# Later weights started by ScalarE in 34 pieces, and work placed anew at three seams of a four-stage block

## The edit

The loads of the weights of the last two stages leave SyncE's blocks 2 and 3; ScalarE starts them one at a time, after the exp of every odd unit from block 1 on. At the seam from attention to swiglu the split of swiglu's weights moves from the last block to the one before, and the router's pieces come two to five units later. At the seam from swiglu to rwkv the first exps stand ahead of the first gate, the k, v, r projections ahead of swiglu's last product, the recurrence ahead of swiglu's last moments. At the seam from rwkv to relu the router's exps and choice, the split of the second weights and the norm of block 1 change places, and rwkv's last norm and its addition move into the first block of the relu stage.

```diff
 # attention: sync
-            if b == 2:
-                load_last(sp)
-            if b == 3:
-                load_last_2(sp)
 # attention: gpsimd, body
-                if b == SEQS - 1 and u == 7:
+                if b == SEQS - 2 and u in (8, 10, 12, 14):
+                    sw.low_bits(pool, u // 2 - 4)
+                if b == SEQS - 1 and u == 12:
                     r.split_x(pool, 0, 0)
-                if b == SEQS - 1 and u == 9:
-                    sw.low_bits(pool)
 # attention: scalar, body
                 exps(b, u)
+                if b >= 1 and u % 2 == 1:
+                    later_loads(act, (b - 1) * HALF + u // 2)
...
-                if b == SEQS - 1 and u == 3:
+                if b == SEQS - 2 and u == 6:
+                    sw.high_bits(act)
+                if b == SEQS - 1 and u == 5:
                     r.normalize(act, 0, first=True)
-                if b == SEQS - 1 and u == 5:
+                if b == SEQS - 1 and u == 8:
                     r.move_xT(act, 0, 0)
-                if b == SEQS - 1 and u == 6:
-                    sw.high_bits(act)
-                if b == SEQS - 1 and u == 8:
+                if b == SEQS - 1 and u == 10:
                     r.exponents(act, 0)
-                if b == SEQS - 1 and u == 11:
+                if b == SEQS - 1 and u == 12:
                     r.normalize(act, 1)
-                if b == SEQS - 1 and u == 13:
+                if b == SEQS - 1 and u == 15:
                     r.move_coef(act, 0, 0)
 # attention: tensor, body: r.move_x from u == 5 to 7, r.take_logits from 7 to 9, r.move_parts from 13 to 14
 # relu experts: gpsimd and scalar, first block
+                if first and i == 5:
+                    before.last_add(pool)
+                if first and i == 3:
+                    before.last_apply(act)
 # rwkv: gpsimd
             if after == 1:
                 r.split_x(pool, 0, 0)
-            if after == 0:
                 r.norm.take_power(pool, 1)
         first.second_power(pool, 1)
-        before.last_power(pool)
         past(0, 0)
         past(0, 1)
+        before.last_power(pool)
         before.last_add(pool)
...
         norm_3.take_power(pool, SEQS - 1)
-        add(SEQS - 1)
+    def last_add(pool):     # the same addition, called in the relu stage
+    def last_apply(act):    # norm_3.apply of the last block, called in the relu stage
 # rwkv: scalar
     squares(b):
-                if b == SEQS - 2 and f == 0:
-                    r.exponents(act, 0)
+                if b == SEQS - 1 and f == 1:
+                    act.wait_ge(front.filled, 3)
+                    r.move_coef(act, 0, 0)
     body(b):
-            if after == 0:
-                act.wait_ge(front.filled, 3)
-                r.move_coef(act, 0, 0)
...
             if after == 0:
-                next_stage().second_high(act)
+                r.normalize(act, 1)
             gate_g(b)
...
             if after >= 2:
                 gate_r(b + 2)
+            if after == 1:
+                r.exponents(act, 0)
+                next_stage().second_high(act)
     at the start:
-        gate_r(0)
         act.wait_ge(decay_done, 3)
         distance(0, 0)
         distance(0, 1)
         for n in range(4):
             exponent(0, n)
+        gate_r(0)
+        first.move_xT(act, 1)
         before.last_apply(act)
-        first.move_xT(act, 1)
         gate_r(1)
         for b in range(SEQS):
             body(b)
-        r.normalize(act, 1)
-        apply_3(SEQS - 1)
 # rwkv: tensor
     body(b):
-            if after == 0:
-                r.move_parts(pe, 0)
             move_x1(b)
...
             if after == 1:
                 r.take_logits(pe, 0)
+            if after == 0:
+                r.move_parts(pe, 0)
             ffn(b)
     at the start:
         project_k(0)
-        before.last_down(pe)
         pe.wait_ge(before.hidden_done, before.hiddens)
         project_vr(0)
+        before.last_down(pe)
 # rwkv: vector
     body(b):
             if after == 1:
                 r.shift(dve, 0)
             if after == 0:
-                r.take_moments(dve, 1)
+                r.choose(dve, 0)
             add_ffn(b)
-            if after == 1:
-                r.choose(dve, 0)
...
+            if after == 1:
+                r.take_moments(dve, 1)
     at the start:
+        recurrence(0)
         before.last_moments(dve)
         first.take_moments(dve, 2)
-        recurrence(0)
         output(0)
 # kernel
-        def load_last(queue):
-            load(queue, items_1a, weights_1a)
-
-        def load_last_2(queue):
-            load(queue, items_1f, weights_1f)
+        later = [(item, weights_1a) for item in items_1a] + [(item, weights_1f) for item in items_1f]
+
+        def later_loads(queue, n):
+
+            for (dst, src), done in later[n:n + 1]:
+                queue.dma_start(dst, src).then_inc(done, 16)
```

More of the change, by code:

```diff
@@ L123, in attention_layer @@
                     weights_loaded, weights_count, constants, constants_count,
-                    fill_constants, load_first, load_next, load_last, load_last_2, sw):
+                    fill_constants, load_first, load_next, later_loads, sw):
     HEADS, D = 16, 8
@@ L575, in body @@
                     weigh(b - 1, UNITS - 2)
-                if b == SEQS - 1 and u == 5:
+                if b == SEQS - 1 and u == 7:
                     r.move_x(pe, 0, first=True)
-                if b == SEQS - 1 and u == 7:
+                if b == SEQS - 1 and u == 9:
                     r.take_logits(pe, 0)
-                if b == SEQS - 1 and u == 13:
+                if b == SEQS - 1 and u == 14:
                     r.move_parts(pe, 0)
@@ L961, in high_bits, with low_bits @@
         high_bits(act, self.weights, self.high, self.high_done)
-    def low_bits(self, pool):
-        low_bits(pool, self.weights, self.high, self.low, self.high_done, self.low_done)
+    def low_bits(self, pool, i):
+        n = list(self.high)[i]
+        low_bits(pool, self.weights, {n: self.high[n]}, self.low, self.high_done, self.low_done, before=i)
 def swiglu_experts_layer(nc, area, ctx, banks, x, x_added, minus_half, w, sw, before,
@@ L1819, in gpsimd @@
         norm_3.take_power(pool, SEQS - 1)
-        add(SEQS - 1)
+    def last_add(pool):
+        pool.wait_ge(yn_done, 4 * SEQS)
+        xs_ = x[:, bass.ds(4 * (SEQS - 1), TILES), :]
+        pool.tensor_tensor(xs_, xs_, yn[:, :, :], ALU.add).then_inc(x_added, 1)
+    def last_apply(act):
+        act.wait_ge(x_added, SEQS - 1)
+        norm_3.apply(act, SEQS - 1, lambda t: yn[:, t, :], lambda t: out3[(SEQS - 1) % 2][:, t, :])
     def scalar(act):
@@ L2144, in rwkv_layer @@
     return stage(sync=sync, gpsimd=gpsimd, scalar=scalar, tensor=tensor, vector=vector, nexts=nexts,
-                 tanh_g_done=tanh_g_done, out3_done=out3_done, x_added=x_added)
+                 last_add=last_add, last_apply=last_apply, tanh_g_done=tanh_g_done, out3_done=out3_done, x_added=x_added)
 INPUTS = ['L0_attn_x', 'L0_attn_W_qkv', 'L0_attn_W_proj', 'L0_attn_b_proj', 'L0_ffn_router', 'L0_ffn_experts_gate',
@@ L2302, in sandwich_kernel @@
                              w_qkv, w_proj, b_proj, weights_0a, 16 * len(items_0a), constants, 6, fill_constants,
-                             load_first, load_next, load_last, load_last_2, sw)
+                             load_first, load_next, later_loads, sw)
         experts = swiglu_experts_layer(nc, sw_area, ctx, banks, x, added[1], minus_half, w0, sw, at, prepare_rwkv,
```

## The computation

```python
x = x + LN(attention(LN(x)))     # causal in blocks of 128 tokens, 16 heads of 8
x = x + LN(swiglu_moe(LN(x)))    # 8 experts, top 2, and a shared one
x = x + LN(rwkv(LN(x)))          # 8 x 256 in the reference's shapes; wkv is a scan in time
x = x + LN(relu_moe(LN(x)))      # 15 experts, top 3, and a shared one

# rwkv, cut:
k, v, sr = xk @ Wk.T, xv @ Wv.T, sigmoid(xr @ Wr.T)
x = x + (sr * wkv(decay, first, k, v)) @ Wo.T
kf = square(relu(xk2 @ Wk_ffn.T))
x = x + sigmoid(xr2 @ Wr_ffn.T) * (kf @ Wv_ffn.T)

# an expert layer, cut:
probs = softmax(x @ router); coef = top-k of probs, other experts 0
out = shared(x) + sum over e of coef[:, e] * expert_e(x)
```

## Where the time went without the edit

| what | before |
|---|---|
| time, median of 3 runs | 884.6 us (879.15 to 887.02) |
| the profiled execution: own time, span | 880.19 us, 878.5 us |
| TensorE matmul busy | 703.7 us (80%) |
| VectorE busy | 676.3 us (77%) |
| ScalarE busy | 472.1 us (54%) |
| GpSimd busy | 464.5 us (53%) |
| mean granted TensorE clock, share of full | 0.922 |
| chain that ended last, by engine | PE 35%, DVE 25%, POOL 11%, issue 11%, SPq 8%, ACT 6%, DMA 3% |
| in that chain, weight loads started by SyncE (SPq L2189) | 3.9% |

### One profiled run, no edit

The page is one execution under the profiler, slowest core; times in us unless marked ns, Lnnn a source line. Parts: engine busy times, 40 slices in busy tenths (PEclk is TensorE's granted clock), DMA queues, the critical chain, the costliest instruction groups (busy, mean ns, idle before and its releaser), DMA issues.

```text
span 878.5 us, 16090 instructions
## 1 busy us (share of the span) xinstructions
PE 703.7 (80%) x5728; PEld 522.5 (59%) x5728; DVE 676.3 (77%) x1802; ACT 472.1 (54%) x939; POOL 464.5 (53%) x487
## 2 busy tenths in 40 slices
PE   2576987868887598888858888876569999999995
PEld 1255765656666476776625545543447778777773
DVE  4565775848786498788778999998557988989874
ACT  4334554535546344544526666664355677776664
POOL 7434554535646465655743455554155666665554
PEclk9688998989998889999979999998688999999997
DMA  5415323632300111221100000000213355335450
GB/s 146 91 28 113 65 53 75 114 82 55 75 5 3 49 50 49 79 69 50 49 1 0 1 1 0 1 1 0 76 54 111 128 188 194 116 146 187 138 187 25
DMA packets 40640, 62.73 MB, mean 71 GB/s; under 512 B 7976, under 2 KB 32184, under 8 KB 37488
## 3 DMA queue, kind: packets, MB, share of 16 engines
q1 hardware_dynamic: 40560, 61.71, 24.7%
HBM read 46.24 MB, written 2.47 MB: 55 GB/s over the span
## 4 chain that ended last, share of the span: by engine, by line
PE 35%; DVE 25%; POOL 11%; issue 11%; SPq 8%; ACT 6%; DMA 3%; POOLq 0%; ACTq 0%; DVEq 0%
PE bank L1462 6%; SPq L2189 4%; POOL re_weighed_low L1336 3%; SPq L236 3%; PE bank L880 3%; PE bank L882 2%; PE bank L881 2%; DMA at_q_rows<-at_max_partsT 2%; DVE sw_gated L1177 2%; PE bank L1946 2%; PE bank L482 2%; PE bank L487 2%; DVE re_weighed_low L1332 2%; PE bank L513 2%; DVE at_neg_max L621 2%
## 5 line engine op out<-in xcount | busy, mean ns | idle before, releaser
L283 POOL TENSOR_SCALAR_AFFINE_SELECT at_probs<-at_probs 128x512 f32<-128x512 f32 x128 | 81.5, 638 | 120.4 <-ACT at_probs L385 119.2
L621 DVE TENSOR_REDUCE at_neg_max<-bank 128x4 f32<-128x512 f32 x128 | 86.1, 685 | 71.8 <-PE bank L487 70.7
L1336 POOL TENSOR_TENSOR re_weighed_low<-re_weighed,re_weighed_high 128x512 fp32r<-128x512 f32 x64 | 87.8, 1372 | 83.4 <-ACT re_weighed_high L1397 70.1
L385 ACT ACTIVATE at_probs<-bank 128x512 f32<-128x512 f32 x128 | 75.7, 594 | 104.4 <-PE bank L513 104.2
L1521 DVE SCALAR_TENSOR_TENSOR re_weighed<-bank,b,re_coefs 128x512 f32<-128x512 f32 x120 | 88.0, 744 | 17.6 <-PE bank L882 17.2
L1397 ACT ACTIVATE re_weighed_high<-re_weighed 128x512 fp32r<-128x512 f32 x128 | 77.6, 627 | 13.2 <-DVE re_weighed L1521 10.8
L513 PE MATMUL bank<-at_q_rows,at_k_rows 128*128 128x128 bf16 x512 | 51.8, 228 | 19.7 <-DMA at_q_rows<-at_max_partsT 19.1
L1392 ACT ACTIVATE re_weighed<-re_weighed 128x512 f32<-128x512 f32 x64 | 40.3, 630 | 46.3 <-DVE re_weighed L1521 46.3
L1028 POOL TENSOR_TENSOR sw_weighed<-sw_hidden,sw_coefs 128x512 f32<-128x512 f32 x32 | 41.2, 1289 | 42.1 <-DVE sw_hidden L1187 39.6
L482 PE MATMUL bank<-at_mask,ident_bf 128*128 128x512 bf16 x128 | 52.8, 413 | 11.6 <-DVE at_neg_max L621 8.0
L1332 DVE SCALAR_TENSOR_TENSOR re_weighed_low<-re_weighed,re_weighed_high 128x512 fp32r<-128x512 f32 x64 | 61.8, 966 | 0.2 <-ACT re_weighed_high L1397 0.2
(11 more groups left out here) (301 smaller groups left out, 1973.0 us busy)
## 6 DMA issues: line engine op xcount, KB each, us to landing
re_coefs<-rer_coefs_kept SPq DMA_DIRECT2D x24, 1280.0 KB, 7.0
sw_coefs<-swr_coefs_kept SPq DMA_DIRECT2D x64, 128.0 KB, 2.9
at_q_rows<-at_q SPq DMA_DIRECT2D x48, 128.0 KB
at_k_rows<-at_k SPq DMA_DIRECT2D x48, 128.0 KB
out<-x_tokens SPq DMA_DIRECT2D x8, 256.0 KB, 2.5
w<-in_L_ffn_eW SPq DMA_DIRECT2D x2, 960.0 KB
at_q_rows<-at_max_partsT SPq DMA_DIRECT2D x48, 8.0 KB, 2.2
x_tokens<-in_L_attn_x SPq DMA_DIRECT2D x1, 256.0 KB, 3.0
```

What stands on the lines that cost most here:

```text
L283: pool.affine_select(out=slot, in_=slot, compare_op=ALU.is_ge, fill=0.0, base=0, pattern=[[0, GROUP], [1, P]], channel_multiplier=-1)\
L385: act.activation(probs[:, n % PROBS, :], key_bank[u % 2][:, :], ACT.Exp, scale=SCALE)\
L621: dve.tensor_reduce(neg_max[:, t, g * GROUP:(g + 1) * GROUP], score_bank[u % 2][:, :].rearrange("p (j k) -> p j k", k=P), AX.X, ALU.max, n ...
L1336: low = engine.tensor_tensor(weighed_low[:, s, :], weighed[:, i % HIDDEN, :], weighed_high[:, s, :].bitcast(FP32), ALU.subtract)
```

## Measured

The edit saved 3.0% of the run time.

The changed kernel takes 856.74 us (median of 4 runs, 855.65 to 859.50) beside 883.9 us for the kernel before (4 runs, 879.15 to 887.02): a ratio of 0.970, with a 95% interval of 0.965 to 0.975. The profiled execution took 856.31 us with a span of 854.5 us, 24.0 us less than before.

A forecast was written before the change was run, and what follows sets the result against it. The prediction took a chain of stages, each touched place's end set by one engine standing in line, not total work, as the bound. It summed 884.6 - 8 - 3 - 3 - 7 - 2 = 861.6, predicting 862 us, range 852 to 877.

The forecast's parts named there:

- the one for the loads: Attention: later weights' starts leave SyncE's queue, 13.7 us off; 4 and 2 us given back, net -8 us.
- those for the first two seams: Attention to swiglu: GpSimd's weight remainders a block ahead, -3 us; swiglu to rwkv: decay exps first, recurrence earlier, -3 us.
- gave 6 back: Attention: ScalarE starts loads among its exps with two key banks to run ahead, 4 us back, plus 2 for small starts.
- the exps' term: Rwkv to relu: removing ScalarE's 7.70 us wait for the router's exps amid the squares gives -7 us.
- the last norm's: Rwkv to relu: TensorE's 7.72 us router-input wait behind the last norm shrinks; late expert choice costs; net -2 us.
- The strongest case against: ScalarE's starts give back all 13.7 us, late coefficients stall the last stage some 12 us: about 886 us; slower, chance 0.05.
- the late coefficients: Last stage: late choice, copy and spreading of coefficients stall its first products by some 12 us, in the opposing case.

## Review

### Why the prediction was right, and where a term was off

The prediction said 862 us, as 884.6 less 23; the kernel takes 856.7. Its order of causes held. Of its terms, the one for the loads was too small and those for the first two seams too large, and that these offset each other is luck.

**The main cause.** The largest part of the gain is that the starts of the later weights no longer stand in SyncE's order ahead of the copies of the row maxima. With the loads alone put back there the kernel took 870.6 us, 13.9 more. The prediction had this, and its price, 13.7 us off SyncE's queue, was right in size, though it spoke of 34 transfers where there are 28. It then gave 6 back, for exps held up on ScalarE, and that step was mis-sized: the net term was 8 and measured 13.9. ScalarE was indeed held, for 2.91 and 4.02 us at the starts behind the two 960 KB transfers, but in the larger hold TensorE was without the row maxima until 170.29 us, so little of the hold was left when the next exp began at 171.46. Here a hold cost what was left of it after the wait that was already there; the chain of before shows that wait in its blocks without loads, as 7.25 and 6.40 us for a transfer of maxima. Against a kernel in which SyncE starts the loads behind the copies, two blocks with ScalarE's starts were 2.4 us longer: that, and not 6, was given back.

**What it was not.** That ScalarE starts the loads, and in pieces, is not what paid. With both bursts (18 and 10 starts in a row) left on SyncE, only behind the next copy of maxima instead of ahead of it, the kernel took 854.8 us, the same as the changed one. The prediction left this open; it priced only the engine that loses and the one that gains. The Trainium skill, on the page "DMA: Bandwidth & Descriptors", section "Issuing engines are not separate DMA queues", says that starting transfers from several engines saves only the sequencer's time for the start. The two kernels with the same time, from ScalarE and from SyncE, agree.

**The seam from attention to swiglu, and the one from swiglu to rwkv.** The prediction gave 3 us to each: to the split of swiglu's weights, moved off GpSimd's last masks, and to rwkv's first exps, moved ahead of the first gate. With both seams put back the kernel took 861.5 us, 4.7 more, and in its trace 2.0 us arise at the first and 1.7 at the second: the direction was right, each term too high. In the second, the recurrence starts 18.0 us earlier than before, where swiglu's first norm starts only 13.9 earlier. Of these 4.1 us 3 go to swiglu's last moments, which VectorE used to do while it waited for the exps and now does between the recurrence and the reciprocal. Which of the moves at a seam gave what was not tested.

**The seam from rwkv to relu.** The prediction took 7 us for the router's exps, for which ScalarE waited in the middle of rwkv's squares, and a net 2 for the last norm that stood ahead of the router's input, less what the late choice of experts costs. The traces of before and after give 9.1 up to the first norm of rwkv's last block, 2.2 of which are given back by the end of that block, and 2.8 won behind it. With the exps alone put back the kernel took 866.1 us, 9.4 more (7.0 by its trace), with the last norm alone 861.1, 4.4 more (2.8 by its trace). So the exps' term was right, and the last norm's was right in its direction: 2.8 less the 2.2 is a net 0.6 and not 2. That the give-back is the choice of experts, which now stands ahead of the last ffn, is read from TensorE's wait of 1.88 us for it there; its place was not tested alone.

**What nobody priced.** In swiglu's block 0 GpSimd's 4.5 us subtraction for the low bits of the last stage's weights now runs beside VectorE's scaling of rwkv's weights, and one of these scalings takes 4.56 us, not 0.27. With GpSimd made to wait for the scalings, the stretch was 2.4 us shorter, yet the kernel took 856.5 us, no less: in the profiled execution TensorE's granted clock in the last block of rwkv was lower, 0.69 and not 0.82, and took 1.4 us of it in six products. The clash also stands in the kernels with the loads or the first two seams put back, so neither of these parts is needed for it. What brought it on is open.

**The sum.** In the traces of before and after, the loads' part is 12.8 us and not 8, the first two seams together 1.8 (with the clash) and not 6, and the last seam 9.6 and not 9. By the medians, the parts put back one at a time add up to 13.9 + 4.7 + 9.4 + 4.4 = 32.4 us, more than the 27.2 that all of them won together. Part of that goes with TensorE's clock: with the router's exps, the last norm or the first two seams put back, two executions of four had a mean granted clock below 0.93 and took 3 to 4 us longer than the other two, while those of the changed kernel lie at 0.930 to 0.934. By the traces the parts are 13.3, 3.7, 7.0 and 2.8, in sum 26.8. The clash (2.4) and the choice ahead of the last ffn (2.2) stand in all these kernels and count against the whole; that leaves 22.2 of the 24.0 us of the profiled executions, and the rest is not assigned.

**The strongest case against** was that ScalarE gives all 13.7 us back and the late coefficients cost 12 more. ScalarE's starts cost 2.4 us in the two blocks, and the late coefficients one wait of 2.06 us.

### What to carry to other kernels

In this kernel a burst of transfer starts cost time where something that was waited for stood behind it in the same engine's order, 13.9 us, and none that was seen one copy later: look for the copies that the chain runs through, and put the burst behind one of them, into the gap before the next, before giving it to another engine. A wait of one engine in the middle of a loop for a result of another engine (here 7.70 us for a small exp) can delay all that stands behind it on the first engine (here it was worth 7 to 9 us); move the small operation to the end of that engine's block. When work comes earlier, check what it now runs beside: a gain at one place can be met by a new clash a few microseconds on.

### What the runs showed of the hardware

- A start behind a 960 KB transfer held the engine that issued it: 7.38 and 2.25 us on SyncE before, 2.91 and 4.02 on ScalarE, 2.82 and 3.82 on SyncE with the burst moved, where most other starts took 0.3 to 0.6.
- A 128x128 fp32 scaling from SBUF to SBUF on VectorE took 4.56 us instead of 0.27 beside a 4.52 us subtraction of 128x2048 on GpSimd, and a 128x4 one 2.10 instead of 0.17 when the same subtraction came later; a gate product of VectorE that reads PSUM, beside it in the kernel before, kept its 0.69 us. The Trainium skill, on the page "SBUF — State Buffer", section "SBUF: two separate sides", calls the port pair that the two engines share an exclusive lock held for the whole instruction. The 4.56 and 2.10 us agree: both operations end within 0.1 us of the end of the subtraction beside them, and so does the 4.56 us one in every kernel that has it.
- The same stretch, the last block of rwkv, ran at a mean granted clock of 0.82 of 2.4 GHz in the changed kernel and 0.69 in the one with GpSimd's wait, though up to there they differ by that one wait in another stage. Both had fallen to 0.50 (1.2 GHz) before, while TensorE stood idle for 5.73 us for a norm. TensorE then ran four transposes and 16 products, waited 1.88 and 1.86 us for the choice of experts, and ran six products, in 2.83 and 4.20 us. The clock was back at 1.00 from 615 us on in the first, ahead of the six, and only at some 619 us in the second, in the midst of them. Why it came back later there is not shown.
